# A decoder layer on eight cores: state scan read from PSUM, chunk choice by transpose, un-normalised feed-forward, and new call orders

## The diff under test

- The inputs of the prefix are multiplied by `carry` once, where the transposed tokens leave PSUM; the chunk's key and value are shifted by 8 tokens, so that a state is the one before its chunk; the last state enters as a seed on the first column in PSUM.
- The scan reads PSUM, and its result goes to `states`; ScalarE's copy is gone. Values are laid out chunk by chunk (`[.., Q, D]`).
- The chunk's part is chosen by transposing a whole PSUM bank (512 columns) and reading every chunk's own 8 columns of it in the join, one run of 8 in 40; `first_chunk` and the 48 `add_chunk` are gone.
- Position tables come from matmuls of two rows of rates, not from GpSimd. Scan tables are made by ScalarE.
- The feed-forward's matmuls read the transposed, un-normalised x2 (first transposed x1 in PSUM, plus the context output); the mean is handled by column means of the weights and the scale is applied behind the matmuls. The normalisation, its transpose and its copy are gone; the router has 8 links in place of 11.
- Each load has a semaphore of its own, and some loads are issued in another place. The order of calls on all engines is new.

```diff
-            for dst, src in ((w_sb["o"], woT), (a_sb, loraA), (b_sb, loraB)):
-                sp.dma_start(dst[:], src).then_inc(wl_ld, 16)
-            for dst, src in ((lnw_sb, lnw), (lnb_sb, lnb), (baseb_sb, baseb), (rb_sb, routb)):
-                sp.dma_start(dst[:], src.partition_broadcast(P)).then_inc(wl_ld, 16)
+            load_w("g", wgT)
+            load_row(lnb_sb[:], lnb, lnb_ld)
+            load_w("o", woT)
+            load_row(lnw_sb[:], lnw, lnw_ld)
...
             def add_ln_bias(n):
-                pool.wait_ge(wl_ld, 16 * 7)
+                pool.wait_ge(lnb_ld, 16)
...
-            position_tables()
             decayed_queries(0)
+            decayed_queries(1)
+            add_ln_bias(0)
+            add_ln_bias(1)
...
             def values(n):
-                    ins = fn(vexp[:, :, :, q], tile(vtok[:, :], D), ACT.Copy, scale=con["chunk"][:, q:q + 1])
+                    ins = fn(vexp[:, :, q, :], tile(vtok[:, :], D), ACT.Copy, scale=con["chunk"][:, q:q + 1])
-            def fetch_states(n, c):
-                act.copy(states[n % 2][:, c, :, 1:NX].rearrange("p j (g q) -> p g j q", q=Q),
-                         st4[c % BANKS]).then_inc(sd_ready, 1)
-            def first_chunk(n, c):
-                fn(tile(oi[:, c * P:(c + 1) * P], D), st4[c % BANKS][:, :, :, 0], ACT.Copy,
-                   scale=con["chunk"][:, 0:1]).then_inc(oi0_ready, 1)
...
+            def seed_states(n, c):
+                w8 = w8_carry[:, c:c + 1] if n == FIRST_MAIN else wpow[:, c, L:L + 1]
+                first = st_kv[c % BANKS][:, 0, :]
+                stt(first, states[(n - 1) % 2][:, c, :, NCH - 1], w8, first, ALU.mult, ALU.add).then_inc(seeded, 1)
             def scan_states(n, c):
-                rows = states[n % 2][:, c].rearrange("p j n -> p (j n)")
-                dve.tensor_tensor_scan(rows, wscan[:, c, :], rows, 0.0, ALU.mult, ALU.add).then_inc(s_ready, 1)
-            def add_chunk(n, c, q):
-                stt(o, st4[c % BANKS][:, :, :, q], con["chunk"][:, q:q + 1], o, ALU.mult,
-                    ALU.add).then_inc(oi_ready[c % BANKS], 1)
+                dve.tensor_tensor_scan(states[n % 2][:, c].rearrange("p j n -> p (j n)"), wscan[:, c, :],
+                                       st[c % BANKS][:], 0.0, ALU.mult, ALU.add).then_inc(s_ready, 1)
             def to_channels(n, c):
-                dve.transpose(oiT[:, w], oi[:, w]).then_inc(oiT_ready, 1)
+                dve.transpose(oiT[:, c, :], st[c % BANKS][:]).then_inc(oiT_ready, 1)
...
-            def transpose_x2n(n):
-                transposes(hs[n % 2], [cols(norm[:, n % 2, :], c) for c in range(KT)]).then_inc(x2nT_full, 1)
+            def transpose_x1(n):
+                transposes(pj[n % 2], [cols(x_sb[:, n, :], c) for c in range(KT)]).then_inc(x1T_full, 1)
+            def base_means():
+                for k in range(KT):
+                    ins = pe.matmul(pj[0][:], mean_of[:], w_sb["base"][:, k, :], start=(k == 0), stop=(k == KT - 1))
+            def second_residual(n):
+                tt(flat(x2nT[:, n % 2]), pj[n % 2][:], flat(yv[:, n % 2]), ALU.add).then_inc(x2nT_ready, 1)
+            def fix_mean(n):
+                stt(x_sb[:, n, :], base_mean, shift[:, n:n + 1], x_sb[:, n, :], ALU.mult, ALU.add).then_inc(fixed, 1)
             def result(n, h):
-                tt(x_sb[:, n, half(h)], x_sb[:, n, half(h)], pj[n % 2][:, half(h)], ALU.add).then_inc(out_ready, 1)
+                stt(x_sb[:, n, half(h)], pj[n % 2][:, half(h)], rstd[3][:, n:n + 1], x_sb[:, n, half(h)], ALU.mult,
+                    ALU.add).then_inc(out_ready, 1)
 ...
-            reciprocal(3)
-            quotient(3)
-            router(2)
-            row_stats(3, 3)
-            moments(3, 3)
-            add_eps(3, 3)
-            result(2, 0)
-            result(2, 1)
-            router(3)
-            result(3, 0)
-            result(3, 1)
+            reciprocal(3)
+            quotient(3)
+            second_residual(3)
+            row_stats(3, 3)
+            router(2)
+            router(3)
+            fix_mean(2)
+            fix_mean(3)
+            result(2, 0)
+            result(2, 1)
+            result(3, 0)
+            result(3, 1)
```

More of the change, by code:

```diff
@@ L52 @@
 RING = 3
-ROUTE = 11
+ROUTE = 8
+RATES = 2 * KT
 CST = {}
@@ L58 @@
 for _n, _w in (("ident", P), ("heads", P), ("iota_n", L + 1), ("iota_r", L), ("chunk", Q), ("expert", NE),
-               ("carry", 1), ("before", T), ("left", T), ("steps", T)):
+               ("carry", 1), ("one", 1), ("after", NCH), ("places", TILES * N)):
     CST[_n] = (_at, _at + _w)
@@ L77, in constants @@
     put("carry", float(half))
-    put("before", np.arange(T)[None])
-    put("left", (T - 1 - np.arange(T))[None])
-    put("steps", (half * T + np.arange(T))[None])
+    put("one", 1.0)
+    put("after", (np.arange(NCH) > 0)[None])
+    t = np.arange(T)
+    grows = [(T - 1 - t, t), (0 * t, half * T + t)]
+    places = np.zeros((P, TILES, KT, P), np.float32)
+    for n in range(TILES):
+        w = slice((n % TT) * P, (n % TT) * P + P)
+        for k in range(RATES):
+            places[k, n, k % KT] = grows[n // TT][k // KT][w]
+    put("places", places.reshape(P, TILES * N))
     return c
@@ L102, in sem @@
             return ctx.enter_context(nc.semaphore(name))
-        cc = sb("cc", [P, CSTW])
-        con = {n: cc[:, a:z] for n, (a, z) in CST.items()}
+        small = CST["places"][0]
+        cc = sb("cc", [P, small])
+        con = {n: cc[:, a:z] for n, (a, z) in CST.items() if z <= small}
         ident, heads = con["ident"], con["heads"]
@@ L140, in decoder_layer @@
         mixes = {n: mix_sb[k % 2] for k, n in enumerate("rkvg")}
-        rT, kT, vT, gT = (sb(n, [P, SETS, KT, P]) for n in ("rT", "kT", "vT", "gT"))
+        rT, kT, gT = (sb(n, [P, SETS, KT, P]) for n in ("rT", "kT", "gT"))
+        vT = sb("vT", [P, KT, L + TILES * P])
         kd, prod = sb("kd", [P, 2, N]), sb("prod", [P, RING, N])
         muls = sb("muls", [P, RING, N])
-        kw, rw = sb("kw", [P, N]), sb("rw", [P, N])
+        kw, rw = sb("kw", [P, KT, P]), sb("rw", [P, KT, P])
         ktok, vtok = sb("ktok", [P, N]), sb("vtok", [P, N])
         bdk, bdr = sb("bdk", [P, NG, P]), sb("bdr", [P, NG, P])
-        vexp = sb("vexp", [P, NG, D, Q])
-        states = [sb(f"states{k}", [P, KT, D, NX]) for k in range(2)]
-        oi, oiT = sb("oi", [P, N]), sb("oiT", [P, N])
+        vexp = sb("vexp", [P, NG, Q, D])
+        states = [sb(f"states{k}", [P, KT, D, NCH]) for k in range(2)]
+        oiT = sb("oiT", [P, KT, GT * Q * D])
         oT = sb("oT", [P, 2, KT, P])
-        growth = oT
-        warm = oiT[:, 0:P]
+        warm = oiT[:, 0, 0:P]
+        places = {n: oiT[0:RATES, 1 + n, :] for n in range(TT)}
         norm = sb("norm", [P, 2, C])
@@ L162, in decoder_layer @@
         rstd = [sb(f"rstd{k}", [P, TILES]) for k in range(4)]
-        shift = {k: sb(f"shift{k}", [P, TILES]) for k in (2, 3)}
+        shift = sb("shift", [P, TILES])
         vctx = sb("vctx", [P, TT, KT, P])
@@ L190, in decoder_layer @@
         ctx_ld = [sem(f"ctx_ld{s}") for s in range(SEGS)]
-        base_ld, out_st = sem("base_ld"), sem("out_st")
-        warm_ready, zeroed, tab_pool, tab_dve, tab_act = (sem(n) for n in (
-            "warm_ready", "zeroed", "tab_pool", "tab_dve", "tab_act"))
+        place_ld = {n: sem(f"place_ld{n}") for n in range(FIRST_MAIN, TILES)}
+        a_ld, b_ld, lnw_ld, lnb_ld, baseb_ld, rb_ld, out_st = (sem(n) for n in (
+            "a_ld", "b_ld", "lnw_ld", "lnb_ld", "baseb_ld", "rb_ld", "out_st"))
@@ L216, in decoder_layer @@
[L216 to L221, removed]
+                             "vexp_ready", "seeded"))
@@ new lines, in decoder_layer @@
+        ds_full, in_full, oiT_ready, s_ready, osum_ready, og_ready = (
+            sem(n) for n in ("ds_full", "in_full", "oiT_ready", "s_ready", "osum_ready", "og_ready"))
+        y_full, cen_ready, x1_ready, kn_ready, knT_full, kp_ready, ol_ready, own_ready = (sem(n) for n in (
+            "y_full", "cen_ready", "x1_ready", "kn_ready", "knT_full", "kp_ready", "ol_ready", "own_ready"))
+        e_ready, ev_ready, cv_ready, sums_ready, total_ready, pq0_ready = (sem(n) for n in (
+            "e_ready", "ev_ready", "cv_ready", "sums_ready", "total_ready", "pq0_ready"))
@@ L226, in decoder_layer @@
+        bmean_full, bmean_ready, amean_full, a_ready = (sem(n) for n in (
+            "bmean_full", "bmean_ready", "amean_full", "a_ready"))
         mid_full, midg_ready, midT_full, midT_ready, ex_ready, route = (sem(n) for n in (
@@ L243, in decoder_layer @@
         by_channel = lambda ap: ap.rearrange("p (c t) -> p c t", c=KT)
+        by_chunk = lambda ap: ap.rearrange("p c (n l) -> p c n l", l=L)
         chunks = lambda ap: tile(flat(ap), L)
+        v_of = lambda n, back: vT[:, :, L + n * P - back:L + n * P - back + P]
         ring = lambda n, j: SLOTS * n + j
@@ L502, in decay_exp, with decay_tables, scan_table, sum_decay @@
```

(147 more changed lines are left out.)

752 lines of the change are left out of this document (322 added, 430 removed).

## What the kernel has to compute

```python
xx = shift(ln(x)) - ln(x)                                  # step 1
r, k, v, g = ((ln(x) + xx * tm) @ W.T for each of four)    # g through a sigmoid
S = w * S + k_t v_t^T;  o_t = r_t (S + u k_t v_t^T)        # scan over tokens, per head
x = x + layernorm(o * g @ Wo.T) * ln_w + ln_b
kt = layernorm(x)                                          # step 2, vt = ctx
y = (A * p + E * vt) / (A * q + E);  p, q, max updated     # scan over tokens, per channel
x = x + y
h = layernorm(x)                                           # step 3
gate = softmax(h @ router_w.T + router_b), two best, renormalised
x = x + h @ base_w.T + base_b + 2.0 * sum_e gate_e * (h @ A_e) @ B_e
```

## Baseline

| | before |
|---|---|
| median of 3 runs, us | 201.49 (200.59 to 201.92) |
| profiled execution's span, us | 196.3 on core 5, the slowest; 189.5 to 196.3 over the cores |
| TensorE busy | 180.1 us, 92% |
| VectorE busy | 148.9 us, 76% |
| ScalarE busy | 105.1 us, 54% |
| GpSimd busy | 108.0 us, 55% |
| HBM read and written | 10.28 MB, 0.52 MB |

### One profiled run, no edit

The page is one execution under the profiler, slowest core; times in us unless marked ns, Lnnn a source line. Parts: engine busy times, 40 slices in busy tenths (PEclk is TensorE's granted clock), DMA queues, the critical chain, the costliest instruction groups (busy, mean ns, idle before and its releaser), DMA issues.

```text
span 196.3 us, 2639 instructions; the slowest of 8 cores (189.5 to 196.3 us)
## 1 busy us (share of the span) xinstructions
PE 180.1 (92%) x792; PEld 138.7 (71%) x792; DVE 148.9 (76%) x286; ACT 105.1 (54%) x251; POOL 108.0 (55%) x114
## 2 busy tenths in 40 slices
PE   7789999799998999999999999699999994967893
PEld 7678888389966886985686487589984463866451
DVE  2769987233799558999876899968997899699361
ACT  2232372999799571427996887497620042404310
POOL 7208766894589418907666699964200259552220
PEclk9998888888888888888888888678888887689999
DMA  6899997000000041000000000003000000000011
GB/s 144 233 325 308 361 210 166 34 0 0 3 2 0 0 172 45 0 0 0 2 0 5 0 0 0 0 0 94 13 3 0 2 0 0 5 0 0 2 53 53
DMA packets 3614, 10.97 MB, mean 56 GB/s; under 512 B 656, under 2 KB 1296, under 8 KB 2832
## 3 DMA queue, kind: packets, MB, share of 16 engines
q1 hardware_dynamic: 3600, 10.80, 19.0%
HBM read 10.28 MB, written 0.52 MB: 55 GB/s over the span
## 4 chain that ended last, share of the span: by engine, by line
PE 59%; DMA 12%; DVE 7%; POOL 6%; SPq 5%; issue 5%; ACT 3%; DVEq 0%; POOLq 0%; ACTq 0%
PE pj L801 20%; DMA rb_sb<-routb 12%; PE hs L813 8%; PE st L826 8%; PE st L840 8%; PE bk L851 6%; PE pj L908 2%; ACT norm L611 2%; POOL rstd L307 2%; PE bk L869 2%; SPq L279 1%; SPq L271 1%; POOL shift L312 1%; PE bk L898 1%; SPq L258 1%
## 5 line engine op out<-in xcount | busy, mean ns | idle before, releaser
L388 POOL TENSOR_TENSOR oT<-oT,muls 128x448 f32<-128x448 f32 (+6 forms) x28 | 24.0, 858 | 8.8 <-DVE muls L1169 6.9
L379 POOL TENSOR_TENSOR prod<-rT,kd 128x512 f32<-128x512 f32 (+6 forms) x28 | 24.3, 881 | 6.6 <-ACT kd L559 4.0
L1178 DVE TENSOR_TENSOR_SCAN states<-wscan,states 128x544 f32<-128x544 f32 x16 | 24.0, 1541 | 3.5 <-ACT states L596 3.5
L813 PE MATMUL hs<-prod,cc 128*128 128x512 f32 (+1 forms) x40 | 22.1, 663 | 3.7 <-issue 1.9
L559 ACT ACTIVATE kd<-kT,wpow 128x16 f32<-128x16 f32 (+5 forms) x96 | 24.0, 332 | 2.0 <-POOL prod L379 2.0
L307 POOL TENSOR_TENSOR rstd<-var,mhalf 128x1 f32<-128x1 f32 x14 | 9.8, 705 | 25.4 <-DVE var L1096 25.4
L840 PEld LDWEIGHTS st<-states,bdr 128*128 128x128 f32 x128 | 19.9, 229 | 3.8 <-issue 3.3
L1122 DVE SCALAR_TENSOR_TENSOR mix_sb<-xx,par,xnT 128x256 f32<-128x256 f32 x32 | 20.3, 699 | 2.2 <-PE pj L801 1.2
L826 PEld LDWEIGHTS st<-vexp,bdk 128*128 128x128 f32 x128 | 18.9, 223 | 2.7 <-issue 2.2
L840 PE MATMUL st<-states,bdr 128*128 128x128 f32 x128 | 20.4, 313 | 0.0
L1187 DVE SCALAR_TENSOR_TENSOR oi<-st,cc,oi 128x128 f32<-128x128 f32 x48 | 16.1, 345 | 5.3 <-ACT oi L603 4.3
(11 more groups left out here) (130 smaller groups left out, 307.9 us busy)
## 6 DMA issues: line engine op xcount, KB each, us to landing
x_sb<-x SPq DMA_DIRECT2D x4, 256.0 KB, 10.0
w_r<-wrT SPq DMA_DIRECT2D x1, 1024.0 KB, 8.2
w_k<-wkT SPq DMA_DIRECT2D x1, 1024.0 KB, 10.9
w_v<-wvT SPq DMA_DIRECT2D x1, 1024.0 KB, 14.5
w_g<-wgT SPq DMA_DIRECT2D x1, 1024.0 KB, 17.0
w_o<-woT SPq DMA_DIRECT2D x1, 1024.0 KB, 18.8
vctx<-ctxT SPq DMA_DIRECT2D x2, 512.0 KB, 10.3
w_r<-baseT SPq DMA_DIRECT2D x1, 1024.0 KB, 5.9
```

The costliest lines, as they stand in the source:

```text
L379: ins = tt(tile(prod[:, k % RING, a:z], L - d), chunks(rT[:, at(n)])[:, :, d:L], src, ALU.mult)
L388: tt(o[:, :, d:L], o[:, :, d:L], tile(muls[:, mul_ring(n, j) % RING, a:z], L - d), ALU.add).then_inc(added, 1)
L813: pe.matmul(hs[k % 2][:, 0:w], heads, prod[:, k % RING, 0:w], start=True, stop=True).then_inc(sum_done, 1)
L1178: dve.tensor_tensor_scan(rows, wscan[:, c, :], rows, 0.0, ALU.mult, ALU.add).then_inc(s_ready, 1)
```

## A guess before measuring

Bound by core: TensorE on slowest core 5, with about 9 us idle on core 2. On core 5, -2 us to the recurrence's end, -5 and -1 us in the tail: -8 from 201.5, a little more at high clock: 192.5 us, range 186 to 198.5.

## On the chip

Faster: a run takes 15.6% less time than it did.

The changed kernel takes 169.41 us (168.99 to 169.53, 4 runs), the kernel before 201.32 us beside it: a ratio of 0.844 (0.839 to 0.848), or 32 us less.

What follows compares the result with a forecast made beforehand.

Steps and rivals of the forecast that it cites:

- The slowest core, core 5, can't gain in the middle, because its matmuls stay the same: Middle stages, core 5: TensorE busy 39.00 us and 50.11 of 52 us; matmuls of projections, head sums and states stay.
- -2 us up to the end of the recurrence: Core 5's sum: load wait gains about 2 us, middle holes about 2, position tables' matmuls cost about 2.
- About 9 us of 91 are idle on a core of high clock, and most of it can go: Two middle stages, core 2: TensorE waits for VectorE, ScalarE and GpSimd; the change can free most of about 9 us.
- GpSimd's wait for seven loads ahead of the bias row goes, about 2 us: Start: bias addition waits for the last load until 34.91 us; a semaphore per load gains core 5 about 2 us.
- In the tail, -5 us behind the second tile's denominator and -1 us ahead of it: Tail: 21.2 us behind the denominator become 16, -5 us; ScalarE's normalising goes ahead of it, -1 us.
- The position tables' matmuls cost about 2 us: Up to the recurrence's end on core 5: a cost of about 2 us for the position tables' matmuls.
- The denser work lets the clock fall: Rival: clock falls in middle (+4.5 us) and tail; with bank-long waits (+6 us), 204 us; slower had chance 0.06.

## Afterwards

### Why the prediction missed: 192.5 us forecast, 169.4 us measured

**The main cause.** TensorE hardly stands idle any more: between the first projection and the last output projection a core of high clock goes from 138.7 us with 15.5 us of idle TensorE to 121.2 us with 1.1 us. What emptied it is several parts together. With the chunk's choice by additions put back into the changed kernel it took 188.1 us, and with ScalarE's copy in front of the scan put back 192.2 us; the stretch grew to 140.0 and 143.8 us again, with 13.0 and 15.4 us of idle TensorE. Either alone gives back as much as the middle had gained (17.5 us). But bank transposes alone in the old order left the cores of high clock at 189.8 to 192.5 us, where they had been (189 to 194 us), and with the bias row's load added at 190.7 to 191.8 us. So these two need the new order of calls or another part of the change beside them. Which one isn't shown: the new order with all old operations wasn't measured, nor the scan from PSUM in the old order, and two parts that bear on the middle were never undone alone: the position tables, which had kept GpSimd for 6.3 us just ahead of its first products, and the new layout of the values, which takes 6.5 us from ScalarE (16.7 to 10.2 us). The parts don't add up to a sum either, since the two undone ones cost 18.1 and 22 us.

**"The slowest core, core 5, can't gain in the middle, because its matmuls stay the same": wrong, and the costliest step.** The prediction reckoned on the slowest core, whose TensorE was busy all through two stages at a granted clock of 0.81, took that clock as a property of the kernel and carried it over: -2 us up to the end of the recurrence. That stretch went from 145.1 to 121.2 us, -23.9 us, and its busy time from 141.3 us at 0.81 to 120.1 us at 0.99. The low clock is a matter of the execution: the kernel before took 194.2 us on a chip where no core was below 0.93, and 198 to 202 us where pairs of cores were at 0.82 to 0.85. The changed kernel had no core below 0.985 in eight executions. About 7 of the 32 us (201.3 less 194.2) are this. Zeroing the prefix bears on it, by how much isn't shown: with the zeroing alone undone the changed kernel took 177.0 us, with a granted clock of 0.81 from 21 to 31 us on every core, where it is 1.00 with zeros. Zeroing alone in the kernel before measured 1.002 (0.999 to 1.005) on a chip where its clock was high anyway, and one of its ten runs still had a die at 0.85 to 0.87. On the two chips where the kernel before had cores at 0.82 to 0.85 in 12 of 14 executions, its two variants without zeros had them in 11 of 11, and the changed kernel with its two variants with zeros in none of 12; those differ in the order of calls too, and zeros alone weren't run there. The prediction didn't mention the zeros.

**"About 9 us of 91 are idle on a core of high clock, and most of it can go": the right mechanism, too small.** The 9 us came from two stages. From 10.3 to 61 us lay another 7.3 us of idle TensorE. Nearly all of it went, not most. And none of it was counted in the forecast of the time, since that went by the core that had little of it.

**"GpSimd's wait for seven loads ahead of the bias row goes, about 2 us": misread.** The chain of waits of the slowest core showed the DMA until 34.91 us, but its table of waits put only 0.2 us of GpSimd's idle time there:

```profile
POOL x_sb L348 <- DMA rb_sb<-routb: 0.2, 1, 0.2
```

GpSimd got there that late by its own work and order. In the old order a separate semaphore and load, together with bank transposes, left TensorE's gap of 4.67 us before the second head sum as it was. In the changed kernel GpSimd is there at 26 us:

```profile
26.03 2.69 POOL L372 TENSOR_TENSOR x_sb<-x_sb,lnb_sb 128x512 f32<-128x512 f32 x2
```

Undoing the semaphore there costs 4.2 to 4.8 us. So it is worth nothing before the rest is changed and over 4 us after it.

**"In the tail, -5 us behind the second tile's denominator and -1 us ahead of it": right in sum, by two misses that cancel.** Measured on the traces, 21.2 us became 17.7 us behind it (-3.5; 16 forecast), and 19.2 us became 17.1 us ahead of it (-2.1): -5.6 us for -6.

**"The position tables' matmuls cost about 2 us": right.** They take 1.98 us of TensorE. That they take 6.3 us from GpSimd at the start was left out of the forecast.

**"The denser work lets the clock fall": didn't happen.** TensorE is 93% busy, and the clock rose. In part that is the zeros: the same kernel without them fell to 0.81 in places and took 177.0 us, so the fear wasn't idle.

### What to carry to other kernels

With hand-ordered engines, undo one part from the end as well as adding one to the start: here the bank transposes were worth nothing in the old order and 18 us in the new one, a load's own semaphore nothing and over 4 us, and only the pair of measurements says that they are worth what else is changed with them. Estimate the most that such a rewrite can give by the busy time of the engine that the other engines feed, over the whole stretch and on the core of the best clock; here that is 138.7 less 15.5, 123.2 us, and 121.2 us were reached, a little less because the busy time fell by 3.1 us as well. A DMA in the chain of waits bounds nothing before the table of waits says how long an engine stood idle for it alone.

### What the runs showed of the hardware

**The granted clock moves by pairs of cores and by the data.** Before, cores 4 and 5 had means of 0.841 and 0.837 while 6 and 7 of the same die had 0.964; from 61 to 100 us the first two were at 0.81 and the others at 1.00. In other executions it was 0 and 1, 2 and 3 or all. The Trainium skill, page "TensorE: Matmul & The Clock Gate", section "Part 1: The HAM clock gate", states a peak-current limit at 13/16 of the clock, which is 0.8125, and that all-zero operands don't trip it. The level agrees with 0.81, and the changed kernel with real numbers in the prefix, 7 us slower and at 0.81 from 21 to 31 us on all cores where zeros leave 1.00, agrees with the second; but the page of the Trainium skill has the whole die slowed, and here two cores of a die were at 0.81 beside two at 1.00, so the measurement decides.

**A gap of TensorE costs more than itself.** On core 2 before, after 4.67 us of idle time, the longest head-sum matmul took 1193 ns where 592 is the median, at a granted clock of 0.50 from 37.3 to 39.3 us: half the full clock, 1.2 GHz in place of 2.4. The Trainium skill, in the same section of the same page, gives these two levels. The changed kernel can still pay this at its start. Before its first projection TensorE stands for 2.1 to 3.1 us, on the slowest core for its weights. On six of the eight cores the clock then averages 0.57 to 0.66 from 11 to 15 us, and the 32 records of that projection take 8.8 to 8.9 us; on the other two, after 2.4 us, the clock stays at 1.00 and they take 7.14 us. On the slowest core:

```profile
PE pj L811 <- DMA w_r<-wrT: 2.9, 1, 2.9
```

**A scan from PSUM costs no more than one in SBUF.** The scan of 512 columns has a median of 1211 ns from PSUM to SBUF and of 1225 ns in place in SBUF, with ScalarE's copy put back. The means differ more, 1209 and 1363 ns, because some scans in SBUF took up to 1814 ns and none from PSUM over 1221; why isn't shown.

**A strided output costs ScalarE.** Writing values with a stride of four elements took ScalarE 1202 ns for 512 columns, without the stride 710 ns.
